# A fused transformer layer: FiLM of three batches among the last attention heads, biases as matmul rows, LayerNorm scales in ACT's copies

### What is the reference?

```python
scores = einsum('bthd,bghd->bhtg', x @ Wq, ctx @ Wk) / sqrt(32)      # 4 heads, 2048 context rows
attn   = softmax over the 32 largest scores of each row, 0 elsewhere
c_t    = attn.mean(heads) @ (ctx @ Wv)                               # per batch 128 x 512
h = layernorm(x) * g_in + b_in
scale_in, shift_in = split(c_t @ W_film_in + b_film_in)
h = h * (1 + gate * scale_in) + gate * shift_in
y = irfft(rfft(h) * rfft(K)) + h * D_skip                            # K: the S4D kernel, 512 x 128
scale_out, shift_out = split(c_t @ W_film_out + b_film_out)
xt = x + y * (1 + gate * scale_out) + gate * shift_out
xt = xt + gelu((layernorm(xt) * g_ffn + b_ffn) @ W1 + b1) @ W2 + b2
out = layernorm(xt) * g_out + b_out
```

### What does the change do?

1. **First exponentials.** ACT runs `exponentials(0)` in pass m = 0, between the two halves of batch 1's keys, instead of at the head of pass m = 1; the table load for it moves ahead of the loop, and the copy of the token mask into pass m = 2.
2. **First loads.** SP loads context chunks 4 and 5 ahead of the S4D coefficients, far constants and small tensors, and two more small tensors (`GFF`, `BFF`) behind those.
3. **LayerNorm of x for FiLM.** Its statistics are taken at the start (`MV2`, `VE2`, `RS2`, `NB2`). ACT normalises in one activation per batch behind the last `powers`, and POOL applies gain and bias (`gains`): batch 0 behind the last magnitudes, the others behind the last head's sum.
4. **Biases as rows.** The FiLM biases lie in four single partitions of `BF` (0, 32, 64, 96), which ACT scales by the gate and to which it adds the 1. `film` starts with one matmul of a row of ones by a bias row for each half. ACT scales C_t by the gate while it copies it out (`CTT`), so that DVE's `modulate` has two operations instead of four and a memset.
5. **FiLM among the last heads.** Behind batch 2's context PE computes C_t of batches 0 to 2, FiLM-in and transform of batch 0 and FiLM-in of batch 1, and only then the last `lags`, batch 3's context, the spectra and C_t of batch 3. POOL's last `powers` moves to DVE (`last_powers`), behind `modulate(0)`.
6. **Batch loop.** FiLM-out is computed from the same `CTT`. ACT copies its scale into `S_OUT`, DVE reads its shift from PSUM.
7. **LayerNorm of the FFN.** Gain and bias move from two DVE operations into ACT's copies of the transposed columns, four activations per batch (`ffn_columns`).
8. **Late loads.** `WFI` is loaded in four pieces two pairs earlier, `WV` behind the last scores, `WFO` in four pieces behind the last masks, `W1` behind batch 3's context, the three remaining vectors behind the second C_t, `W2` behind the last x3.

The diff, cut to its core:

```diff
 # SP
             for n in range(2, 4):
                 load_ctxT(n)
+            for n in (4, 5):
+                eng.wait_ge(S_["kt_ps"], n - 3)
+                load_ctxT(n)
             for n, a in ((2, "C_re"), (3, "C_im")):
...
-            for n in (4, 5):
-                eng.wait_ge(S_["kt_ps"], n - 3)
-                load_ctxT(n)
+            load(GFF[:, :], I["g_ffn"], "ld_small")
+            load(BFF[:, :], I["b_ffn"], "ld_small")
             eng.wait_ge(S_["zero"], 1)
...
-            eng.wait_ge(S_["ct_ps"], 1)
+            eng.wait_ge(S_["x3"], B)
             load(W2[:, :, :], I["W2"].rearrange("(k p) n -> p k n", p=P), "ld_w2")
 # POOL
+            def gains(b):
+                eng.wait_ge(S_["xn"], b + 1)
+                link(eng.tensor_tensor(XL[:, b, :], XL[:, b, :], G_IN, ALU.mult))
+                eng.tensor_tensor(XL[:, b, :], XL[:, b, :], B_IN, ALU.add).then_inc(S_["xlg"], 1)
...
             for i in range(2, NT + 2):
                 q, k = divmod(i, 4)
-                if k == 0 and q:
+                if k == 0 and 1 <= q < 4:
                     powers(q - 1)
                 add_head(i - 2)
...
+                if i == NT - 1:
+                    eng.wait_ge(S_["ld_vin"], 32)
+                    gains(0)
+            for b in range(1, B):
+                gains(b)
 # ACT
-            for m in range(NPH + 3):
+            eng.preload_act_table_set("natural_log_exp_and_others")
+            for m in range(NPH + 1):
                 q, late = divmod(m, 2)
-                if 1 <= m <= NPH:
+                if 2 <= m:
                     exponentials(m - 1)
...
                     if q < 4:
                         powers(q)
+                    if q == 3:
+                        eng.wait_ge(S_["nb"], 1)
+                        eng.wait_ge(S_["masked"], NT - 3)
+                        for b in range(B):
+                            eng.activation(XL[:, b, :], XT[:, b, :], ACT.Identity, bias=NB2[:, b:b + 1],
+                                           scale=RS2[:, b:b + 1]).then_inc(S_["xn"], 1)
+                        eng.wait_ge(S_["ld_bf"], 64)
+                        for r in (0, 64):
+                            eng.activation(BF[r:r + 1, :], BF[r:r + 1, :], ACT.Identity,
+                                           bias=c("one")[r:r + 1, :], scale=MG[r:r + 1, 0:1]).then_inc(S_["bf"], 1)
+                        for r in (32, 96):
+                            eng.activation(BF[r:r + 1, :], BF[r:r + 1, :], ACT.Copy,
+                                           scale=MG[r:r + 1, 0:1]).then_inc(S_["bf"], 1)
                 else:
                     for part in ((0, 1), (2, 3)):
                         if m + 1 < NPH:
                             scores(m + 1, part)
+                        if m == 0 and part[0]:
+                            exponentials(0)
                         if q + 1 < B:
                             context_keys(q + 1, part)
...
+            eng.wait_ge(S_["ct_ps"], 1)
+            eng.wait_ge(S_["masked"], NT - 4)
+            for k in range(KD):
+                eng.activation(CTT[:, k, 0:3 * T], PS[:, k, 0:3 * T], ACT.Copy, scale=MG[:, 0:1])\
+                   .then_inc(S_["ct_sb"], 1)
+            attended_rows(3, range(4))
+            attended(3)
...
+            def ffn_columns(b):
+                eng.wait_ge(S_["th_ps"], b + 1)
+                for k in range(KD):
+                    last = eng.activation(TT[:, k, b * T:(b + 1) * T], PS[:, 5, k * P:(k + 1) * P], ACT.Identity,
+                                          bias=BFF[:, k:k + 1], scale=GFF[:, k:k + 1])
+                last.then_inc(S_["th_sb"], 1)
+            eng.wait_ge(S_["powers"], 4)
+            for b in range(B):
+                eng.wait_ge(S_["fo_ps"], b + 1)
+                eng.wait_ge(S_["x3"], b)
+                eng.activation(S_OUT, PS[:, 6, :], ACT.Copy).then_inc(S_["s_out"], 1)
+                if b:
+                    ffn_columns(b - 1)
 # DVE
+            def modulate(b):
+                xl = XL[:, b, :]
+                eng.wait_ge(S_["xlg"], b + 1)
+                eng.wait_ge(S_["fi_ps"], b + 1)
+                link(tt(xl, PS[:, 0, :], xl, mul))
+                tt(xl, xl, PS[:, 1, :], add).then_inc(S_["x2"], 1)
...
+            modulate(0)
+            last_powers()
+            modulate(1)
+            diagonal(3)
             eng.wait_ge(S_["ld_k"], 16)
             tt(KRAW[:, :, 0], KRAW[:, :, 0], DSK[:, :], add).then_inc(S_["kraw"], 1)
...
-                link(film(U[1], PS[:, 6, :], BFO[:, 0, :]))
-                link(film(U[3], PS[:, 7, :], BFO[:, 1, :]))
+                eng.wait_ge(S_["s_out"], b + 1)
                 eng.wait_ge(S_["y_ps"], b + 1)
-                link(tt(U[1], PS[:, 2, :], U[1], mul))
-                link(tt(U[1], U[1], U[3], add))
+                link(tt(U[1], PS[:, 4, :], S_OUT, mul))
+                link(tt(U[1], U[1], PS[:, 7, :], add))
 # PE
+            def film(b, w, bank, row, sem):
+                for j in range(2):
+                    r = slice(row + 32 * j, row + 32 * j + 1)
+                    mm(PS[:, bank + j, :], c("ones")[r, :], BF[r, :], start=True, stop=False)
+                for j in range(2):
+                    for k in range(KD):
+                        last = mm(PS[:, bank + j, :], CTT[:, k, b * T:(b + 1) * T], w[k][:, j * D:(j + 1) * D],
+                                  start=False, stop=k == KD - 1)
+                last.then_inc(S_[sem], 1)
...
+            last.then_inc(S_["ct_ps"], 1)
+            eng.wait_ge(S_["ld_far"], 16)
+            eng.wait_ge(S_["bf"], 4)
+            eng.wait_ge(S_["ld_wfi"], 16 * KD)
+            film_in(0)
+            transform(0)
+            film_in(1)
+            lags(3)
+            attended_rows(3, range(4))
+            context_rows(3)
+            attended(3)
...
+            eng.wait_ge(S_["spec"], 3)
+            eng.wait_ge(S_["ld_wfo"], 16 * KD)
+            film_out(0)
+            inverse(0)
+            for b in range(1, B):
+                transform(b)
                 if b + 1 < B:
+                    film_in(b + 1)
+                film_out(b)
+                inverse(b)
+                if b >= 2:
+                    eng.wait_ge(S_["th_sb"], b - 1)
+                columns(b - 1, 5, 0, "th_ps")
```

More of the change, by code:

```diff
@@ L93, in shape_constants @@
     put("mhalf", -0.5)
+    put("one", 1.0)
     put("sel", (q[:, None] % B == np.arange(B)[None, :]).astype(float))
@@ L933, in _ @@
             eng.reciprocal(RDEN[:, :], RDEN[:, :]).then_inc(S_["rden"], 1)
+            eng.wait_ge(S_["rstd"], 3)
+            eng.scalar_tensor_tensor(out=NB2[:, :], in0=MV2[:, :, 0], scalar=-1.0, in1=RS2[:, :], op0=mul, op1=mul)\
+               .then_inc(S_["nb"], 1)
             link(eng.memset(FT[:, :], 0.0))
-            for i in range(NT + 4):
+            for i in range(NT + 2):
                 q, k = divmod(i, 4)
@@ new lines, in film_in, with film_out, transform @@
+            def film_in(b):
+                if b:
+                    eng.wait_ge(S_["x2"], b)
+                eng.wait_ge(S_["ct_sb"], KD if b < 2 else KD + 1)
+                film(b, WFI, 0, 0, "fi_ps")
+            def film_out(b):
+                eng.wait_ge(S_["x3"], b)
+                film(b, WFO, 6, 64, "fo_ps")
+            def transform(b):
+                eng.wait_ge(S_["x2"], b + 1)
+                eng.wait_ge(S_["yf"], b)
+                for n, m in enumerate(("fxa", "fxb")):
+                    last = mm(PS[:, 2 + n, :], c(m), XL[:, b, :], start=True, stop=True)
+                last.then_inc(S_["xf_ps"], 1)
@@ new lines, in inverse @@
+            def inverse(b):
+                eng.wait_ge(S_["yf"], b + 1)
+                eng.wait_ge(S_["x3"], b)
+                mm(PS[:, 4, :], c("ga"), U[0], start=True, stop=False)
+                mm(PS[:, 4, :], c("gb"), U[2], start=False, stop=True).then_inc(S_["y_ps"], 1)
+            eng.wait_ge(S_["ld_wv"], 16)
+            eng.wait_ge(S_["cct_sb"], 3)
+            eng.wait_ge(S_["s_sb"], 2 * GC * NPH)
+            for k in range(KD):
+                for j in range(KV):
+                    last = mm(PS[:, k, 0:3 * T], WV[:, j, k * P:(k + 1) * P], CCT[:, j, 0:3 * T],
+                              start=j == 0, stop=j == KV - 1)
@@ L1282, in _ @@
             last.then_inc(S_["ct_ps"], 1)
-            eng.wait_ge(S_["ct_sb"], KD)
-            eng.wait_ge(S_["ld_wfi"], 16)
-            def film(b, w, bank, sem):
-                for j in range(2):
-                    for k in range(KD):
-                        last = mm(PS[:, bank + j, :], TT[:, k, b * T:(b + 1) * T], w[:, k, j * D:(j + 1) * D],
-                                  start=k == 0, stop=k == KD - 1)
-                last.then_inc(S_[sem], 1)
-            film(0, WFI, 4, "fi_ps")
```

190 lines of the change are left out of this document (80 added, 110 removed).

### What did one profiled run look like?

One profiled execution on the slowest core, in us unless ns is written; L12 is line 12 of the kernel. 1 busy time (PEld: TensorE's weight loads), 2 busy tenths in 40 slices (PEclk: granted clock), 3 DMA queues, 4 the chain that ended last, 5 costly groups with the idle time before them and its releaser, 6 DMA issues.

```text
span 876.0 us, 9936 instructions
## 1 busy us (share of the span) xinstructions
PE 680.3 (78%) x3780; PEld 312.1 (36%) x3780; DVE 387.5 (44%) x1204; ACT 262.0 (30%) x556; POOL 222.3 (25%) x137
## 2 busy tenths in 40 slices
PE   5856449738351988984999999977835999999997
PEld 2322125314231533432444444444332333333333
DVE  4947988968972504775100252036353111111104
ACT  2928689478761110000221001137110111001110
POOL 2493976848788100000000010000021000000003
PEclk9976678868585898997899999989957999999999
DMA  9850322404434393000002305000564699999934
GB/s 289 300 210 1 95 73 77 164 1 159 153 117 105 109 399 112 0 1 0 0 1 72 120 1 192 1 0 1 193 243 166 261 372 365 386 376 370 366 110 143
DMA packets 63553, 133.67 MB, mean 153 GB/s; under 512 B 8016, under 2 KB 18192, under 8 KB 62992
## 3 DMA queue, kind: packets, MB, share of 16 engines
q1 hardware_dynamic: 59104, 123.65, 39.1%
q0 software_dynamic: 1920, 6.29, 2.5%
q10 hardware_dynamic: 2480, 3.08, 1.1%
HBM read 122.59 MB, written 8.32 MB: 149 GB/s over the span
## 4 chain that ended last, share of the span: by engine, by line
PE 63%; DVE 14%; ACT 9%; DMA 7%; POOL 4%; issue 3%; SPq 1%; DVEq 0%; ACTq 0%; POOLq 0%
PE PS L1322 7%; PE PS L1458 6%; PE PS L1328 6%; PE PS L1476 6%; PE PS L1289 5%; PE PS L1126 4%; PE PS L1159 4%; PE PS L1482 3%; PE PS L1345 3%; PE PS L1463 3%; DMA AR<-in_ctxT 3%; PE PS L1202 3%; DVE AR L883 2%; PE PS L1176 2%; DMA token_rows<-AR 2%
## 5 line engine op out<-in xcount | busy, mean ns | idle before, releaser
L394 POOL TENSOR_TENSOR RS<-VE,CST 128x1 f32<-128x1 f32 (+2 forms) x19 | 12.2, 644 | 342.7 <-DVE VE L805 336.2
L1176 PE MATMUL PS<-AR,QT 32*128 32x512 f32 x128 | 45.3, 792 | 48.3 <-ACT AR L558 47.8
L1159 PE MATMUL PS<-AR,WK 128*128 128x512 f32 x96 | 53.7, 715 | 22.5 <-DMA AR<-in_ctxT 22.5
L1095 DVE COPY AR<-PS 128x512 f32<-128x512 f32 x10 | 6.8, 691 | 138.3 <-PE PS L1126 138.3
L842 DVE MAX8 KA<-AR 128x8 f32<-128x64 f32 x512 | 66.4, 212 | 1.3 <-issue 1.0
L1289 PE MATMUL PS<-AR,TT 128*128 128x512 f32 x128 | 60.0, 625 | 2.2 <-ACT TT L698 2.2
L1322 PE MATMUL PS<-TT,AR 128*128 128x512 f32 x128 | 57.5, 612 | 0.7 <-issue 0.7
L536 ACT ACTIVATE TT<-PS 128x512 f32<-128x512 f32 x12 | 7.2, 597 | 169.9 <-PE PS L1126 169.9
L525 POOL DMA_INDIRECT AR<-expert_rows,SLU x8 | 8.3, 1037 | 194.4 <-DMA expert_rows<-TT 192.2
L1476 PE MATMUL PS<-AR,TT 128*32 128x512 f32 x512 | 56.4, 592 | 0.8 <-issue 0.8
L1126 PE MATMUL PS<-CST,AR 128*128 128x128 f32 x152 | 25.4, 306 | 40.8 <-DMA AR<-token_rows 18.9
(11 more groups left out here) (275 smaller groups left out, 1202.7 us busy)
## 6 DMA issues: line engine op xcount, KB each, us to landing
AR<-in_w SPq DMA_DIRECT2D x32, 2048.0 KB, 12.5
AR<-in_ctxT SPq DMA_DIRECT2D x16, 768.0 KB, 8.4
AR<-in_ctx SPq DMA_DIRECT2D x16, 768.0 KB, 7.5
AR<-in_W SPq DMA_DIRECT2D x2, 4096.0 KB, 20.5
token_rows<-AR SPq DMA_DIRECT2D x1, 2560.0 KB, 15.0
AR<-token_rows SPq DMA_DIRECT2D x5, 512.0 KB, 6.8
X<-in_x SPq DMA_DIRECT2D x2, 1024.0 KB, 5.5
AR<-AR POOLq DMA_DIRECT2D x8, 256.0 KB, 3.8
```

The lines of the kernel that those rows point to most:

```text
L1159: last = mm(PS[:, 4 + n % 2, :], WK[:, j, :], CXT[slot][:, j, :], start=j == 0, stop=j == KV - 1)
L1176: mm(PS[:, 2 * (k % 2) + j, :], QT[r, t], KT[b % 2][r, cols], start=True, stop=False)
```

### How long did it take before?

| | us |
|---|---|
| median of 3 runs | 873.84 |
| lowest and highest | 873.22, 873.89 |
| the profiled execution's own time | 877.79 |
| its span, first to last instruction | 876.0 |

### Did it help?

Faster: a run takes 2.6% less time than it did.

The changed kernel takes 850.16 us (median of four runs, 849.05 to 855.11) against 873.87 for the kernel before, timed beside it: a ratio of 0.9735, 95% interval 0.9696 to 0.9773. That is 23.7 us faster; 28.1 were forecast, and 846.

What follows compares the result with a forecast made beforehand. No one engine was taken to bound the heads, which hand work among ACT, DVE, PE and loads; PE bounds the stage from there to the FFN. 7.6 + 20.5 = 28.1 off 873.84 gives 845.7, said as 846; range 839 to 860.

Steps and rivals of the forecast that it cites:

- Part one: Early heads: first exponentials ahead of batch 1's second keys gain 8.6 - 1.0 = 7.6 us, bounds 3.0 and 8.6.
- The 1.0 for the load order: First loads: SP's later issues delay the store of zeros and the keys; 1.0 us taken, up to 5.6 possible.
- nothing needs sooner: Batch 1's keys: the chunk before the last waits some 2 us longer for its copy, at no cost.
- Part two: Last heads to FFN: FiLM inside the last heads starts the FFN 20.5 us earlier, bounds 6.6 and 29.
- At 0.55 each: ACT ahead of the last exponentials: eight activations at half of 1.09 us each, 4.4 in all.
- Film_out(0) with 1.8 lost: PE behind the spectra: film_out(0) loses 1.8 us and, with the inverse at 1.7, ends at 337.5.
- The price of the pair: FiLM calls: two bias rows run side by side for 0.86 us; sixteen changes at 0.17 add 2.7.
- The early gain: Rival, chance 0.15: first loads hold the store of zeros, keys land 5.6 us late; 850.6, or 853.6 without DVE's slack.
- FiLM isn't dearer on PE: Denies a rival, chance 0.14: bias rows run one after another, 6.9 us, and hand-overs lose clock, 4; time 857.
- PE isn't kept at 1.2 GHz: Denies a rival, chance 0.05: PE stays at 1.2 GHz between 269.7 and 326.3; slower, at 888 us.
- The cover of the S4D kernel's trip: Before the spectra: the DRAM trip ends at 312.2, PE needs it at 317.6, so 5 us of cover.
- a FiLM call of over 8.6 us: Sign against part two: any FiLM call on PE lasting over 8.6 us would show it wrong.

Runs made afterwards that it cites:

- b_exp: The kernel before with only the first exponentials moved ahead of the second half of batch 1's keys: 865.28 us, ratio 0.9894.
- after: The changed kernel as it is, in its first timing and profile: median 850.16 us, ratio 0.9735 to the kernel before; the profiled execution took 855.11 us.
- a_loads: The changed kernel with context chunks 4 and 5 loaded behind the small tensors, as before the change: 851.36 us, ratio 0.9743.
- a_noexp: The changed kernel with the first exponentials back at the head of the second pass: 860.28 us, ratio 0.9845.
- after_again: The changed kernel, unaltered, timed and profiled a second time: 852.34 us, ratio 0.9753 to the kernel before.
- a_late: The changed kernel with ACT's eight new activations behind the copies of attended(2) and POOL's gains behind its sums: 847.41 us, ratio 0.9692.
- a_spec: The changed kernel with the third spectrum in a bank film_out(0) doesn't write, so PE doesn't wait for the spectra's copies: 848.07 us, ratio 0.9702.
- a_nobias: The changed kernel without the eight pairs of bias rows, leaving out FiLM's biases and the added 1: 837.33 us, ratio 0.9580.
- a_serial: The changed kernel with each FiLM bias row issued ahead of its own half of the matmuls: 858.25 us, ratio 0.9821.
- a_cols: The changed kernel with PE doing batch 1's text columns before it waits for the last key copies: 850.88 us, ratio 0.9737.

### Why was the prediction right in kind and 4 us short?

**Part one, 7.6.** Right: in b_exp, which has this part alone, the second exponentials come 6.8 earlier, the seventh 7.7 (224.51 instead of 232.25) and the FFN 7.1, and the median is 8.7 lower. Its sum was 8.6 - 1.0, and both terms were off a little. The 1.0 for the load order was not needed (SP's rows of after, and a_loads). In its place the QT copy is later: "nothing needs sooner" the last keys' copies was wrong, since PE's text columns wait for them. That costs 0.7 when PE runs on at full clock (QT copy at 64.57 in a_loads against 63.91), and in some executions the queries' clock as well, 3.3 (67.20). This fall of the clock was not foreseen.

In the changed kernel something is lost again between the sixth and the seventh exponentials. ACT's rows of these and DVE's mask between them, in the kernel before and then in a_loads:

```profile
207.32 0.42 ACT L566 ACTIVATE SM<-V 128x1 f32<-128x1 f32 x2
232.25 0.44 ACT L566 ACTIVATE SM<-V 128x1 f32<-128x1 f32 x2 [0.25 <-DVE EV L878]
```

```profile
211.90 3.08 DVE L883 SCALAR_TENSOR_TENSOR AR<-AR,V 128x2048 f32<-128x2048 f32 x1 [0.66 <-ACT AR L576]
```

```profile
198.22 0.42 ACT L597 ACTIVATE SM<-V 128x1 f32<-128x1 f32 x2
225.32 0.44 ACT L597 ACTIVATE SM<-V 128x1 f32<-128x1 f32 x2 [0.51 <-DVE EV L925]
```

```profile
202.79 5.00 DVE L930 SCALAR_TENSOR_TENSOR AR<-AR,V 128x2048 f32<-128x2048 f32 x1 [0.64 <-ACT AR L607]
```

The sixth come 9.1 earlier, the seventh 6.9: the mask takes 5.00 us instead of 3.08, beside POOL's products, and the seventh wait for DVE. The mask is as long in all eleven profiles with part two (4.99 to 5.01), a_noexp's too, and not in b_exp (3.10). So the 2 us belong to part two, for which the forecast had no such term; which edit brings them no run shows. That the seventh are early by nearly the 7.6 of part one is in part luck.

**Part two, 20.5.** The mechanism was right, and the size depends on the clock in film_out(0). From the seventh exponentials to the FFN the kernel before takes 185.9. It is 17.5 less in a_loads and 17.3 in after, where film_out(0) ran at a granted clock of 0.70, and 21.0 in after_again and 21.1 in a_noexp, where it ran at full clock. The forecast lies between them. By a_loads' rows, measured less forecast (the forecast's 2.7 for changes stands as 0.34 in each of the eight FiLM calls):

| Step | forecast | measured | difference |
|---|---|---|---|
| ACT's eight activations | 4.4 | 5.96 | +1.6 |
| C_t and its copies, 264.25 to 277.39 | 11.8 | 13.1 | +1.3 |
| film_in(0), modulation, transform, film_in(1), to 297.19 | 21.1 | 19.8 | -1.3 |
| lags to the spectra's copies, to 320.97 | 24.4 | 23.8 | -0.6 |
| film_out(0) and inverse, to 334.06 | 11.5 | 13.1 | +1.6 |
| loop and tail, to 393.69 | 59.1 | 59.6 | +0.5 |

The sum is 3.1, which is the 20.5 less 17.5 but for rounding. Two terms were mis-sized. "At 0.55 each" for the activations came from PSUM copies of 512 columns; these take 0.73 with all 128 partitions (2.92 for four) and 0.79 with one (257.24 to 260.38 for four), and a_late shows that they are on the path. "Film_out(0) with 1.8 lost": it lost 3.3 in a_loads and nothing in after_again, and the 1.7 us of copies ahead of it are avoidable too, as a_spec shows. The loss that had been put behind C_t's copies, 1.8 in film_in(0), fell in C_t itself in a_loads (10.96, and 7.13 for film_in(0)'s 16); in after film_in(0) had it (8.83). What the single edits of part two are worth beyond this, the move of FiLM among the heads above all, is read from the rows; no run takes them apart.

**The bias rows.** The price of the pair was right: 0.86 plus two changes at 0.17 is 1.20, and a_nobias gives 1.17. The passage from whole matmuls to a row and back costs 8.12 - 6.95 - 0.86 = 0.31 for a pair and (9.36 - 6.95 - 4 x 0.43) / 2 = 0.34 in a_serial, about 0.16 a change. The Trainium skill (TensorEngine Tiling (Array Packing), Key Properties) says that a change of tiling mode drains the engine. These times agree with that; that a drain is what takes them is not shown.

**The rivals and the signs.** The early gain isn't given back by the loads: a_loads. FiLM isn't dearer on PE by rows one behind the other: those would be a_serial, 858.25. Its other half, that hand-overs lose clock, is in the table. PE isn't kept at 1.2 GHz: from C_t to film_out(0) (268.81 to 325.72 in after) the granted clock is 0.94, and 1.00 from 334 to 354. The cover of the S4D kernel's trip held: back at 307.70 in a_loads, film_out(0) at 320.97. One sign of being wrong in part two did come up, a FiLM call of over 8.6 us: in after film_in(0) is 9.9 and film_out(0) 11.4. It stood against the forecast's own sum, which has 9.6 for these two calls. And C_t starts at 268.81 in after and 264.25 in a_loads, not 8 us before 269.7, for the slow queries, the mask and the eight activations ahead of it.

Together 7.6 less 6.9 and 20.5 less 17.5 are 3.7 of the 4.4 us that were missed: 24.4 off the median of 873.87 is 849.5, and 850.16 was measured. The rest is not traced. a_loads' own median is 22.6 below the kernel before, and both profiles of the unchanged kernel have the slow queries, so a sum by one trace can't be right to a microsecond. What sets the clock in one execution and not in another, with equal code, stays open: the waits named above go with it, but only a_spec's edit takes one away, and a_cols, which shortens the other, was too close to the changed kernel to say that it cures it.

### What carries over to other kernels?

Work that is new on an engine is placed where that engine waits anyway: eight activations ahead of the exponentials cost 2.9 us, behind the copies that wait for TensorE nothing that the trace shows. A wait of TensorE for a bank between two full stretches is priced with the clock that may fall behind it, here 1.7 and up to 3.3 us; in the three profiles with a free bank neither was paid. A price for a new instruction is taken from a row with its own operands, since the copies of the same width were a quarter too cheap. And a trace is compared pair by pair: the 2 us that the longer mask took back don't show in a total.

### What was not expected of the hardware?

An activation of 512 elements on one partition took as long as one on 128: 0.79 and 0.73 us. One bias row and two on different groups of 32 partitions took the same 1.05 us. DVE's mask of 2048 columns took 5.00 us in one place and 3.08 in the same place of the kernel before, both times beside products on POOL. And the granted clock fell to 1.2 GHz in the queries behind waits of 1.59 and 1.80 us, but not behind 0.69 to 1.20, where its course from 32 us on was another; ahead of film_out(0) the same wait of 1.66 or 1.67 us was followed by low clock in some profiles and by full clock in others.
